# A quarter of the projection unit behind the speculative products, and 2 KB rows for the first block's weights

## The chip, the cores and the metric

The kernel runs on one core of one Trainium2 chip. The metric is the device time of one execution in microseconds (us). Before the change the median of 3 runs is 6864.05 us (6862.68 to 6869.19).

## The reference, cut to what matters

1250 rows of 512 numbers go through a layer norm and ten propagation steps over a graph, and are added back. Then a second layer norm gives `x_t`, and a recurrent cell that chooses one of four weight sets in each step runs over the 1250 rows one after the other:

```python
def step(carry, x_t):
    h, c = carry
    sel_in = jnp.concatenate([h, c, x_t], axis=-1)
    logits = sel_in @ W_sel.T + b_sel
    onehot = jax.nn.one_hot(jnp.argmax(logits, axis=-1), Sx, dtype=x_t.dtype)
    g_all = jnp.einsum('bi,sgi->bsg', x_t, W_ih) + jnp.einsum('bh,sgh->bsg', h, W_hh) + b_ih + b_hh
    g = jnp.einsum('bsg,bs->bg', g_all, onehot)
    h2, c2 = _lstm_activate(g, c)
    return ((h2, c2), h2)
```

Here the batch is 1, `h` and `c` have 512 numbers, `W_ih` is 4 x 2048 x 512 and `W_hh` is 4 x 2048 x 512. No step can begin before the state of the one before it is there.

## The kernel before, in words

Each engine has its own program, written out by hand; semaphores join them. The graph part fills about the first 1230 us. Three parts come behind it.

**The first block's projection.** The products of the inputs with `W_ih` are made ahead of the recurrence, in blocks of 64 rows (`TB`). A block has 64 units of 128 outputs (4 sets x 4 gates x 4 pieces). The units of the first block come in 16 rounds of 4. For each unit SyncE (`sp`) loads 256 KB into one of the 4 slots of `wring`, as 128 partitions x 4 runs of 512 bytes (`load_unit`); TensorE (`pe`) waits for the slot, multiplies 4 times (one for each 128 of the 512 inputs, `k`), waits for its own result (`proj_mm`), and gives the slot back (`wring_free`). VectorE takes the result out of PSUM into `gxb`. ScalarE and GpSimd split the recurrent weights into halves at the same time.

**The recurrence.** 1250 steps. While the steps of one block run, the next block is projected, one unit in each step (the first 1216 steps, `AHEAD`; the last 34 have no unit). In one step:
- TensorE makes the logits from `lx_now`, the cell `c` (`acts`) and the output gate times its weights (`owsel`, `tanc`).
- It goes into one of four *leaves* of a tree of branches (`of_set(guess, guessed)`): a guess of the weight set, read one step before from `pick_row`. In the leaf it makes the recurrent products of three gates with the guessed set (`cell_products`), then reads the next guess into a register, waits for `pick_ready`, reads the true choice `pick` into a register, and compares. Where the guess was right it raises `settled` and makes the fourth gate's products (`output_products`). Where it was wrong, both products are repeated with the chosen set (`repeated`).
- VectorE finds the choice (`choose`: `lmax`, `lmark`, `pick`) from the logits, and makes the new state (`cell`): `hsum` waits for the products and for `settled`, then `gates`, `osum` (it waits for the fourth gate), `cprod`, the new `c`, `osig`, `owsel`, `hparts`. ScalarE makes the tanhs (`acts`, `otan`, `tanc`).
- Behind the leaf TensorE makes the unit: it waits until GpSimd has copied the unit's weights out of the ring (`wcur_set`), and multiplies 4 times `wcur` x `xcur` into `unit_ps`.
- ScalarE takes the unit out of PSUM into `gxb` (`unit_out`), behind `tanc` in its own order. GpSimd waits for `unit_out` before it copies the next unit's weights from `wring` into `wcur`, because there is one `wcur`. SyncE refills the ring.

**The end.** The state's history is transposed and added to the rows.

The order around the change is set by the written program of each engine alone.

Of the kernel before, what the change touches and what calls it, by code (L numbers as in the profile page):

```python
# [5 lines left out]
def gnn_then_selected_lstm(  # L6
# [26 lines left out]
    N, D = x.shape  # L33
# [3 lines left out]
    KC = D // P  # L37
    S = w_sel_x.shape[2]
    G = 4
    SUB = D // P  # L40
# [8 lines left out]
    TB = 64  # L49
# [20 lines left out]
    with ctx:  # L70
# [9 lines left out]
        xT = sb("xT", [P, KC, NP], f32)  # L80
# [62 lines left out]
        wring = sb("wring", [P, SUB, KC, P], f32)  # L143
# [31 lines left out]
        unit_ps = ps[:, 3, 0:TB]  # L175
# [106 lines left out]
        @block.sync  # L282
        def _(sp):

            sp.wait_ge(zero_set, 1)
            sp.dma_start(X[:, 0:RT - 1, :], x[0:(RT - 1) * P, :].rearrange("(t p) d -> p t d", p=P)).then_inc(x_in, 16)
            sp.dma_start(X[0:LAST, RT - 1, :], x[(RT - 1) * P:N, :]).then_inc(x_in, 16)

            sp.wait_ge(zero_set, 2)
            for b in range(2):  # L290
                sp.dma_start(adj[b].rearrange("(p n) -> p n", p=P), Adj1[:, :]).then_inc(adj_zeroed, 16)

            for b in range(2):
                sp.wait_ge(scattered[b], 16 * EIT * (NQ // 2))
            rows = [one[0:NN].rearrange("(t p n) -> p t n", p=P, n=NP) for one in adj]
            for r in range(RT):
                sp.dma_start(Adj1[:, r * NP:(r + 1) * NP], rows[0][:, r, :]).then_inc(adj_in[r], 16)
                if r >= 2:
                    sp.wait_ge(adj_sum, r - 1)
                sp.dma_start(sim[:, r % 2, :], rows[1][:, r, :]).then_inc(adj_in[r], 16)  # L300

            sp.wait_ge(x1_ready, 1)
            sp.dma_start(x1_dram.rearrange("(t p) d -> p t d", p=P), X[:, :, :]).then_inc(x1_out, 16)
            sp.wait_ge(lx_ready, 1)
            sp.dma_start(pick_dram.rearrange("(t p) -> p t", p=P), pick_t[:, :], allow_slow_non_contiguous=True).then_inc(lx_out, 16)

            sp.wait_ge(x1_out, 16)
            sp.wait_ge(graph_free, 1)
            w_units = w_ih.rearrange("p s g (k u n) -> p s g k u n", k=KC, u=SUB)
            order = [0, 1, 3, 2]  # L310

            def load_unit(q, g, u):
                sp.dma_start(wring[:, u, :, :], w_units[:, bass.ds(q % S, 1), order[g], :, u, :].rearrange("p a k n -> p (a k) n")
                             ).then_inc(wring_in[u], 16)

            with sp.Fori(0, S) as q:
                for g in range(G):
                    for u in range(SUB):
                        sp.wait_ge(wring_free, sp.snap(q * (G * SUB) + (g * SUB + u + 1)))
                        load_unit(q, g, u)  # L320
            sp.wait_ge(lx_out, 16)
            sp.dma_start(pick_row[0:1, :], pick_dram.rearrange("(a t) -> a t", a=1)).then_inc(rows_in, 16)
            sp.wait_ge(wring_free, UNITS + SUB)
            for g in range(G):
                for u in range(SUB):
                    if g > 0:
                        sp.wait_ge(wcur_set, (g - 1) * SUB + u + 1)
                    load_unit(sp.snap(0), g, u)
            with sp.Fori(1, (BLOCKS - 1) * S) as q:
                for g in range(G):  # L330
                    for u in range(SUB):
                        sp.wait_ge(wcur_set, sp.snap(q * (G * SUB) + ((g - 1) * SUB + u + 1)))
                        load_unit(q, g, u)

            sp.wait_ge(wcur_set, AHEAD)
            for u in range(SUB):
                sp.wait_ge(wring_in[u], 16 * BLOCKS * SG)

            for t in range(RT):
                b = t % 2  # L340
                if t >= 2:
                    sp.wait_ge(out_sum, SUB * (t - 1))
                sp.dma_start(x1_t[:, b, :], x1_dram[t * P:(t + 1) * P, :]).then_inc(x1_back[b], 16)
            for b in range(2):
                sp.wait_ge(out_done[b], 16 * (RT // 2))
# [552 lines left out]
        def _(pe):  # L898
# [76 lines left out]
            pe.wait_ge(lx_ready, 1)  # L975

            with pe.Fori(0, SG) as q:
                for u in range(SUB):
                    pe.wait_ge(wring_in[u], pe.snap(q * 16 + 16))
                    pe.sem_inc(pieces_seen, 1)  # L980
                    pe.wait_ge(proj_out, pe.snap(q * SUB + (u + 1)))
                    for k in range(KC):
                        last = nc.tensor.matmul(ps[:, 4 + u, 0:TB], wring[:, u, k, :], xT[:, k, 0:TB], start=(k == 0), stop=(k == KC - 1))  # L983
                    last.then_inc(proj_mm, 1)
                    pe.wait_ge(proj_mm, pe.snap(q * SUB + (u + 1)))
                    pe.sem_inc(wring_free, 1)

            for b in range(WB):
                pe.wait_ge(whh_low[b], WIT + 1)
# [1 line left out]
            def logits(n):  # L991
                pe.wait_ge(lx_set, n)
                nc.tensor.matmul(logit_ps, ones[:, 0:1], lx_now[:, :], start=True, stop=False)  # L993
                pe.wait_ge(c_ready, n)
                for k in range(SUB):
                    nc.tensor.matmul(logit_ps, acts[:, 3 * SUB + k:3 * SUB + k + 1], wselT[:, k, :], start=False, stop=False)  # L996
                pe.wait_ge(tanc_ready, n)
                pe.wait_ge(owsel_ready, n)
                for k in range(SUB):
                    last = nc.tensor.matmul(logit_ps, tanc[:, k:k + 1], owsel[:, k, :], start=False, stop=(k == SUB - 1))  # L1000
                last.then_inc(logits_mm, 1)
# [36 lines left out]
            pe.sem_inc(pick_seen, 1)  # L1038
            pe.reg_load(guess_next, pick_row[0:1, 0:1])

            def step(t, n):
                pe.reg_mov(guess, guess_next)

                def guessed(s):
                    logits(n)
                    pe.wait_ge(h_ready, n)
                    cell_products(s, guess_mm)
                    pe.reg_load(guess_next, pick_row[0:1, bass.ds(t + 1, 1)])
                    pe.wait_ge(pick_ready, n)
                    pe.sem_inc(pick_seen, 1)  # L1050
                    pe.reg_load(chosen, pick[0:1, 0:1])
                    with pe.If_eq(chosen, S - s):
                        pe.sem_inc(settled, 1)
                        output_products(s)
# [8 lines left out]

            with pe.Fori(0, AHEAD) as t:
                n = pe.snap(t + 1)
                step(t, n)
                pe.wait_ge(wcur_set, n)
                for k in range(KC):
                    last = nc.tensor.matmul(unit_ps, wcur[:, k, :], xcur[:, k, :], start=(k == 0), stop=(k == KC - 1))  # L1069
                last.then_inc(unit_mm, 1)  # L1070

            with pe.Fori(AHEAD, N) as t:
                step(t, pe.snap(t + 1))

            pe.wait_ge(hist_free, N + 2)
            for t in range(RT):
# [61 lines left out]
```

## Time and profile before

| | us |
|---|---|
| median of 3 runs | 6864.05 |
| the profiled execution | 6865.91 |
| its span | 6864.2 |
| TensorE busy in the span | 6126.8 (89%) |
| VectorE busy in the span | 3617.9 (53%) |
| ScalarE busy in the span | 1804.5 (26%) |
| GpSimd busy in the span | 1685.8 (25%) |

### The profile page before, as it was taken

Reading aid. Unit: us, or ns where it says so; the run is one execution under the profiler, and the core shown is the slowest. Engines: PE = TensorE matmul, PEld = TensorE weight load, DVE = VectorE, ACT = ScalarE, POOL = GpSimd, SP = SyncE. Lnnn points to the kernel's source line nnn. Section 1 sums busy time; section 2 is a strip of 40 time slices with the busy share of each in tenths; the row PEclk is TensorE's granted clock in tenths of the full one; section 3 lists DMA queues with packets and bytes.
Section 4 is the critical chain, followed back from the end, with each engine's and each line's share of the span. In section 5 each row is a group of like instructions: output and inputs, shape, how many; then the busy total and the mean of one; then the engine's idle time right before and its main releaser. Section 6 shows DMA issues by size and latency. Waiting matters only on the chain.

```text
span 6864.2 us, 340774 instructions
## 1 busy us (share of the span) xinstructions
PE 6126.8 (89%) x126674; PEld 4106.7 (60%) x126675; DVE 3617.9 (53%) x19152; ACT 1804.5 (26%) x6561; POOL 1685.8 (25%) x4128
## 2 busy tenths in 40 slices
PE   6727999679999999999999999999999999999986
PEld 3423444566666666666666666666666666666664
DVE  5453111235555556555665555566556665565555
ACT  1001000412233233222332332233333333233321
POOL 5732111412222222222222222222222222222220
PEclk8758999579999999999999999999999999999999
DMA  3220000522222122222222222222222222222210
GB/s 94 1 77 0 0 0 0 177 70 60 60 61 61 57 61 62 58 60 61 64 63 61 62 61 61 60 62 64 61 61 63 64 63 61 60 63 61 61 52 27
DMA packets 715589, 389.97 MB, mean 57 GB/s; under 512 B 47835, under 2 KB 703579, under 8 KB 715296
## 3 DMA queue, kind: packets, MB, share of 16 engines
q1 hardware_dynamic: 684322, 369.66, 18.4%
q0 software_dynamic: 24192, 0.10, 1.1%
q10 hardware_dynamic: 7038, 19.69, 0.9%
q8 instruction: 28, 0.46, 0.0%
q14 instruction: 9, 0.07, 0.0%
HBM read 370.96 MB, written 18.38 MB: 57 GB/s over the span
## 4 chain that ended last, share of the span: by engine, by line
PE 70%; issue 6%; DVE 6%; DMA 0%; DVEq 0%; SPq 0%; POOL 0%; ACT 0%; POOLq 0%
PE ps L1007 33%; PE ps L1069 15%; PE ps L1016 8%; PE ps L1000 5%; PE ps L996 4%; DVE hsum L837 2%; PE ps L993 2%; PE ps L983 2%; DVE osum L845 1%; DVE acts L855 1%; DVE gates L842 1%; DVE osum L848 1%; DVE cprod L851 0%; PE ps L972 0%; DMA wring<-in_w_ih 0%
## 5 line engine op out<-in xcount | busy, mean ns | idle before, releaser
L1007 PE MATMUL ps<-WH,hparts 128*2 128x384 f16 x49760 | 2297.3, 326 | 194.4 <-issue 173.2
L837 DVE TRANSPOSE_TENSOR_REDUCE hsum<-ps 128x12 f32<-128x384 f32 x1250 | 728.8, 583 | 1784.5 <-PE ps L1007 1774.2
L1007 PEld LDWEIGHTS ps<-WH,hparts 128*2 128x2 f16 x49760 | 1042.4, 83 | 1046.7 <-issue 297.0
L1069 PE MATMUL ps<-xcur,wcur 128*128 128x64 f32 x9728 | 1342.8, 281 | 89.1 <-issue 15.1
L1069 PEld LDWEIGHTS ps<-xcur,wcur 128*128 128x128 f32 x9728 | 1179.3, 191 | 276.6 <-issue 213.6
L449 POOL COPY xT<-hfull 128x4 f32 x1250 | 239.5, 192 | 3721.7 <-DVE hfull L866 3721.7
L465 POOL COPY wcur<-wring 128x512 f32<-128x512 f32 x1216 | 743.4, 611 | 449.7 <-ACT gxb L593 447.8
L1016 PEld LDWEIGHTS ps<-WH,hparts 128*2 128x2 f16 x40000 | 596.7, 83 | 359.0 <-issue 316.6
L1016 PE MATMUL ps<-WH,hparts 128*2 128x128 f16 x40000 | 775.4, 219 | 8.6
L578 ACT ACTIVATE gx_now<-gxb 128x16 f32 x1250 | 269.7, 216 | 1832.6 <-DVE pick L831 1709.3
L963 PE MATMUL ps<-O,Adj 128*128 128x512 f16 x3000 | 650.3, 380 | 77.2 <-DVEq L743 77.2
L593 ACT ACTIVATE gxb<-ps,ubias,gscale 128x64 f32 x1216 | 562.2, 462 | 331.9 <-PE ps L1069 252.1
L581 ACT ACTIVATE acts<-gates 128x12 f32<-128x12 f32 x1250 | 265.4, 212 | 1370.6 <-DVE gates L842 1370.6
L963 PEld LDWEIGHTS ps<-O,Adj 128*128 128x128 f16 x3000 | 294.1, 98 | 433.3 <-issue 81.1
L996 PE MATMUL ps<-wselT,acts 128*1 128x4 f32 x10000 | 439.4, 166 | 19.6 <-DVE acts L855 4.4
L1000 PE MATMUL ps<-owsel,tanc 128*1 128x4 f32 x10000 | 428.1, 166 | 0.0
L845 DVE TRANSPOSE_TENSOR_REDUCE osum<-ps 128x4 f32<-128x128 f32 x1250 | 385.6, 308 | 0.2
L749 DVE SCALAR_TENSOR_TENSOR Adj<-ps,Adj 128x512 f32<-128x512 f32 x100 | 69.2, 692 | 582.2 <-PE ps L963 582.2
L996 PEld LDWEIGHTS ps<-wselT,acts 128*1 128x1 f32 x10000 | 319.6, 81 | 57.1 <-DVE acts L855 48.0
L1000 PEld LDWEIGHTS ps<-owsel,tanc 128*1 128x1 f32 x10000 | 326.1, 81 | 30.7
L583 ACT ACTIVATE otan<-osum 128x4 f32<-128x4 f32 x1250 | 256.6, 205 | 264.4 <-DVE osum L848 264.4
L370 POOL DMA_INDIRECT adjacency<-total,where_ x168 | 261.0, 1553 | 129.4 <-issue 81.0
(147 smaller groups left out, 5001.8 us busy)
## 6 DMA issues: line engine op xcount, KB each, us to landing
wring<-in_w_ih SPq DMA_DIRECT2D x1280, 256.0 KB, 2.9
gxb<-in_w_hh ACTq DMA_DIRECT2D x32, 512.0 KB, 4.0
adjacency<-Adj SPq DMA_DIRECT2D x2, 6400.5 KB, 24.7
Adj<-adjacency SPq DMA_DIRECT2D x10, 640.0 KB, 7.3
sim<-adjacency SPq DMA_DIRECT2D x10, 640.0 KB, 6.5
adjacency<-total,where_ POOLq DMA_INDIRECT x168
x_rows<-X SPq DMA_DIRECT2D x1, 2560.0 KB, 8.7
wring<-x_rows SPq DMA_DIRECT2D x10, 256.0 KB, 3.6
```

Source lines behind the costliest of these rows:

```text
L465: pool.tensor_copy(wcur[:, :, :], wring[:, u, :, :]).then_inc(wcur_set, 1)
L578: act.activation(gx_now[:, :], gxb[:, bass.ds(t % (2 * TB), 1), bass.ds(r * (G * SUB) - G * SUB, G * SUB)].rearrange("p t c -> p (t c)"), ...
L581: act.activation(acts[:, 0:3 * SUB], gates[:, :], ACT.Tanh, scale=1.0 / GATE_SCALE).then_inc(acts_ready, 1)
L593: act.activation(gxb[:, bass.ds(((b + 1) % 2) * TB, TB), bass.ds(i, 1)].rearrange("p t c -> p (t c)"), unit_ps, ACT.Identity, scale=gscale ...
L837: dve.tensor_reduce(hsum[:, :], gate_ps.rearrange("p (c q) -> p c q", q=32), AX.X, ALU.add, apply_transpose=True).then_inc(turned, 1)
L845: dve.tensor_reduce(osum[:, 0, :], ogate_ps.rearrange("p (c q) -> p c q", q=32), AX.X, ALU.add, apply_transpose=True).then_inc(oturned, 1)
L963: last = nc.tensor.matmul(ps[:, r % 8, :], M_parts[:, m_part, c, r * P:(r + 1) * P], old[:, o_part, c, :], start=(c == 0 and m_part + o_pa ...
L996: nc.tensor.matmul(logit_ps, acts[:, 3 * SUB + k:3 * SUB + k + 1], wselT[:, k, :], start=False, stop=False)
L1000: last = nc.tensor.matmul(logit_ps, tanc[:, k:k + 1], owsel[:, k, :], start=False, stop=(k == SUB - 1))
L1007: last = nc.tensor.matmul(gate_ps[32 * j:32 * j + 2, :], hparts[:, k, :], WH[:, s * KC + k, part, j, 0:3 * P], start=(k == 0 and part == 0 ...
L1016: last = nc.tensor.matmul(ogate_ps[32 * j:32 * j + 2, :], hparts[:, k, :], WH[:, s * KC + k, part, j, 3 * P:4 * P], start=(k == 0 and part ...
L1069: last = nc.tensor.matmul(unit_ps, wcur[:, k, :], xcur[:, k, :], start=(k == 0), stop=(k == KC - 1))
```

## The change

Three things are moved, and nothing else of what is computed.

```diff
             with sp.Fori(0, S) as q:
                 for g in range(G):
-                    for u in range(SUB):
-                        sp.wait_ge(wring_free, sp.snap(q * (G * SUB) + (g * SUB + u + 1)))
-                        load_unit(q, g, u)
+                    for k in range(KC):
+                        sp.wait_ge(wring_free, sp.snap(q * (G * KC) + (g * KC + k + 1)))
+                        sp.dma_start(wring[:, k, :, :].rearrange("p u n -> p (u n)"),
+                                     w_ih[:, bass.ds(q, 1), order[g], k * D:(k + 1) * D].rearrange("p a n -> p (a n)")
+                                     ).then_inc(wring_in[k], 16)
...
             with pe.Fori(0, SG) as q:
-                for u in range(SUB):
-                    pe.wait_ge(wring_in[u], pe.snap(q * 16 + 16))
-                    pe.sem_inc(pieces_seen, 1)
-                    pe.wait_ge(proj_out, pe.snap(q * SUB + (u + 1)))
-                    for k in range(KC):
-                        last = nc.tensor.matmul(ps[:, 4 + u, 0:TB], wring[:, u, k, :], xT[:, k, 0:TB], start=(k == 0), stop=(k == KC - 1))
-                    last.then_inc(proj_mm, 1)
-                    pe.wait_ge(proj_mm, pe.snap(q * SUB + (u + 1)))
-                    pe.sem_inc(wring_free, 1)
+                for k in range(KC):
+                    for u in range(SUB):
+                        if u == 0:
+                            pe.wait_ge(wring_in[k], pe.snap(q * 16 + 16))
+                            pe.sem_inc(pieces_seen, 1)
+                        if k == 0:
+                            pe.wait_ge(proj_out, pe.snap(q * SUB + (u + 1)))
+                        last = nc.tensor.matmul(ps[:, 4 + u, 0:TB], wring[:, k, u, :], xT[:, k, 0:TB], start=(k == 0), stop=(k == KC - 1))
+                        if k == KC - 1:
+                            last.then_inc(proj_mm, 1)
+                        elif u == SUB - 1:
+                            last.then_inc(wring_free, 1)
+                pe.wait_ge(proj_mm, pe.snap(q * SUB + SUB))
+                pe.sem_inc(wring_free, 1)
...
                 for k in range(SUB):
+                    if k == SUB - 1:
+                        pe.wait_ge(owsel_ready, n)
                     nc.tensor.matmul(logit_ps, acts[:, 3 * SUB + k:3 * SUB + k + 1], wselT[:, k, :], start=False, stop=False)
                 pe.wait_ge(tanc_ready, n)
-                pe.wait_ge(owsel_ready, n)
...
+            def unit_products(first, last):
+                for k in range(first, last):
+                    ins = nc.tensor.matmul(unit_ps, wcur[:, k, :], xcur[:, k, :], start=(k == 0), stop=(k == KC - 1))
+                return ins
...
                     cell_products(s, guess_mm)
+                    if with_unit:
+                        pe.wait_ge(wcur_set, n)
+                        unit_products(0, 1)
                     pe.reg_load(guess_next, pick_row[0:1, bass.ds(t + 1, 1)])
                     pe.wait_ge(pick_ready, n)
...
-                step(t, n)
-                pe.wait_ge(wcur_set, n)
-                for k in range(KC):
-                    last = nc.tensor.matmul(unit_ps, wcur[:, k, :], xcur[:, k, :], start=(k == 0), stop=(k == KC - 1))
-                last.then_inc(unit_mm, 1)
+                step(t, n, True)
+                unit_products(1, KC).then_inc(unit_mm, 1)
```

In the first block a slot of the ring now holds one `k` of four units, loaded in runs of 2 KB. On TensorE, in each leaf of the tree, the rows of the program were these (the names are the tiles above, `[waits ...]` the semaphores):

```order
L1007 MATMUL ps<-WH,hparts 2x384 [waits h_ready]
L1007 MATMUL ps<-WH,hparts 2x384 x31
L1048 ISA
L1048 TENSOR_LOAD pick_row
L1051 TENSOR_LOAD pick [waits pick_ready]
L1052 COMPARE_AND_BRANCH
L1016 MATMUL ps<-WH,hparts 2x128 x32
```

and are now:

```order
L1015 MATMUL ps<-WH,hparts 2x384 [waits h_ready]
L1015 MATMUL ps<-WH,hparts 2x384 x31
L1051 MATMUL ps<-xcur,wcur 128x64 [waits wcur_set]
L1064 ISA
L1064 TENSOR_LOAD pick_row
L1067 TENSOR_LOAD pick [waits pick_ready]
L1068 COMPARE_AND_BRANCH
L1024 MATMUL ps<-WH,hparts 2x128 x32
```

The first product of the unit, with its wait for `wcur_set`, has moved ahead of the two register loads and of the branch. In the first block's projection, TensorE's rows of one round were these:

```order
L981 ISA [waits wring_in0]
L983 MATMUL ps<-xT,wring 128x64 [waits proj_out]
L983 MATMUL ps<-xT,wring 128x64 x3
L981 REGISTER_ALU [waits proj_mm,wring_in1]
L983 MATMUL ps<-xT,wring 128x64 [waits proj_out]
L983 MATMUL ps<-xT,wring 128x64 x3
```

and so on to `wring_in3`; now they are:

```order
L986 REGISTER_ALU
L987 MATMUL ps<-xT,wring 128x64 [waits proj_out]
L987 MATMUL ps<-xT,wring 128x64 [waits wring_in1]
L987 MATMUL ps<-xT,wring 128x64 x3
L987 MATMUL ps<-xT,wring 128x64 [waits wring_in2]
L987 MATMUL ps<-xT,wring 128x64 x3
L987 MATMUL ps<-xT,wring 128x64 [waits wring_in3]
L987 MATMUL ps<-xT,wring 128x64 x3
L979 REGISTER_ALU [waits proj_mm]
```

(with the four first products of the round ahead of the first two rows). The wait for TensorE's own result stands once in a round of 16 products and no more behind every four.

## Rows read from the trace of the kernel before

**Rows 1.** The page's costliest groups: busy us, mean ns of one | idle before

```profile
L1007 PE MATMUL ps<-WH,hparts 128*2 128x384 f16 x49760 | 2297.3, 326 | 194.4 <-issue 173.2
L1069 PE MATMUL ps<-xcur,wcur 128*128 128x64 f32 x9728 | 1342.8, 281 | 89.1 <-issue 15.1
```

**Rows 2.** Timeline of a step with a right guess: start us, us, engine, line

```profile
3003.66 0.47 ACT L593 ACTIVATE gxb<-ps,ubias,gscale 128x64 f32 x1 [0.22 <-issue]
3003.97 1.47 PE L1007 MATMUL ps<-WH,hparts 128*2 128x384 f16 x32
3004.40 0.14 DVE L831 TENSOR_REDUCE pick<-lmark 1x1 int32<-1x4 f32 x1
3004.46 0.61 POOL L465 COPY wcur<-wring 128x512 f32<-128x512 f32 x1 [0.47 <-ACT gxb L593]
3005.34 0.46 PEld L1016 LDWEIGHTS ps<-WH,hparts 128*2 128x2 f16 x32 [0.30 <-issue]
3005.49 0.58 DVE L837 TRANSPOSE_TENSOR_REDUCE hsum<-ps 128x12 f32<-128x384 f32 x1 [0.94 <-PE ps L1007]
3006.10 1.10 PE L1069 MATMUL ps<-xcur,wcur 128*128 128x64 f32 x8
3007.01 0.21 ACT L586 ACTIVATE tanc<-acts 128x4 f32<-128x4 f32 x1
3007.54 0.46 ACT L593 ACTIVATE gxb<-ps,ubias,gscale 128x64 f32 x1 [0.33 <-PE ps L1069]
3007.74 1.47 PE L1007 MATMUL ps<-WH,hparts 128*2 128x384 f16 x32
3008.17 0.61 POOL L465 COPY wcur<-wring 128x512 f32<-128x512 f32 x1 [0.39 <-ACT gxb L593]
```

**Rows 3.** Timeline of the step before it, where the choice came last

```profile
3000.73 0.15 DVE L831 TENSOR_REDUCE pick<-lmark 1x1 int32<-1x4 f32 x1
3001.72 0.58 DVE L837 TRANSPOSE_TENSOR_REDUCE hsum<-ps 128x12 f32<-128x384 f32 x1 [0.84 <-PEq L1053]
```

**Rows 4.** Timeline of a step with a wrong guess

```profile
3011.96 0.14 DVE L831 TENSOR_REDUCE pick<-lmark 1x1 int32<-1x4 f32 x1
...
3013.52 1.47 PE L1007 MATMUL ps<-WH,hparts 128*2 128x384 f16 x32 [0.52 <-issue]
3015.11 0.58 DVE L837 TRANSPOSE_TENSOR_REDUCE hsum<-ps 128x12 f32<-128x384 f32 x1 [3.01 <-PE ps L1007]
3015.36 1.10 PE L1069 MATMUL ps<-xcur,wcur 128*128 128x64 f32 x8
3016.63 0.20 ACT L586 ACTIVATE tanc<-acts 128x4 f32<-128x4 f32 x1
3016.94 0.46 ACT L593 ACTIVATE gxb<-ps,ubias,gscale 128x64 f32 x1
3017.36 1.47 PE L1007 MATMUL ps<-WH,hparts 128*2 128x384 f16 x32
```

**Rows 5.** Single lines, whole loop: duration ns min/median/max, first and last start

```profile
L465 POOL COPY wcur<-wring x1216: 611/611/618, 1440.5 to 6672.8; 128x512 f32<-128x512 f32 x174
L1053 PEldq EVENT_SEMAPHORE  x922: 51/51/51, 1444.9 to 6679.6; - x185
```

**Rows 6.** The same of TensorE's sequencer, in one step (3003.9 to 3005.4)

```profile
L1048 PEldq FUSED_REGOPS  x1: 37/37/37, 3004.2 to 3004.2; - x1
L1048 PEldq TENSOR_LOAD <-pick_row x1: 308/308/308, 3004.2 to 3004.2; - x1
L1050 PEldq EVENT_SEMAPHORE  x1: 51/51/51, 3004.6 to 3004.6; - x1
```

**Rows 7.** The first block's projection: groups, timeline, busy time by window

```profile
L983 PE MATMUL ps<-xT,wring 128*128 128x64 f32 x512 | 125.7, 427 | 55.7 <-DMA wring<-in_w_ih 20.9 <-PE ps L983 20.6 <-DVE gxb L799 14.2
...
1431.75 1.97 PE L983 MATMUL ps<-xT,wring 128*128 128x64 f32 x8 [0.43 <-PE ps L983]
...
1300.00:1400.00 100.00, 77.62 (x317) 70.47 (x317) 15.36 (x40) 35.26 (x75) 37.20 (x48) 0.50 0.56 170
```

**Rows 8.** Window of steps without a unit: PE busy first, the clock third from last

```profile
6720.00:6820.00 100.00, 72.55 (x2050) 42.78 (x2042) 54.52 (x300) 18.23 (x87) 8.25 (x42) 1.00 0.00 0
```

More of the change, by code:

```diff
@@ L1039, in _, with step @@
             pe.reg_load(guess_next, pick_row[0:1, 0:1])
-            def step(t, n):
+            def unit_products(first, last):
+                for k in range(first, last):
+                    ins = nc.tensor.matmul(unit_ps, wcur[:, k, :], xcur[:, k, :], start=(k == 0), stop=(k == KC - 1))
+                return ins
+            def step(t, n, with_unit):
                 pe.reg_mov(guess, guess_next)
@@ L1065, in _ @@
                 n = pe.snap(t + 1)
-                step(t, n)
-                pe.wait_ge(wcur_set, n)
-                for k in range(KC):
-                    last = nc.tensor.matmul(unit_ps, wcur[:, k, :], xcur[:, k, :], start=(k == 0), stop=(k == KC - 1))
-                last.then_inc(unit_mm, 1)
+                step(t, n, True)
+                unit_products(1, KC).then_inc(unit_mm, 1)
             with pe.Fori(AHEAD, N) as t:
-                step(t, pe.snap(t + 1))
+                step(t, pe.snap(t + 1), False)
             pe.wait_ge(hist_free, N + 2)
```

## The prediction, made before the changed kernel was run

> **What bounds the kernel now.** I read the page first. Its costliest groups are TensorE's recurrent products and the unit, 2297.3 and 1342.8 us [rows 1], but a busy engine need not be the one that sets the end, so I went on to one step of the recurrence in the timeline.
>
> How long is a step? The copy of a unit's weights stands once in each step that has a unit: 1216 times, the first at 1440.5, the last at 6672.8 us [rows 5]. That is 5232.3 / 1215 = 4.306 us a step. `settled` is raised outside a repeat only, 922 times [rows 5], so 922 steps have a right guess and 294 a wrong one. From product start to product start a step takes 3007.74 - 3003.97 = 3.77 us where the guess is right [rows 2] and 3017.36 - 3013.52 = 3.84 us from the repeated products on where it is wrong [rows 4]; the repeat itself comes on top.
>
> What ends last in a right step? The products start at 3003.97 and end at 3005.44. `hsum` starts 0.05 later, `tanc` 1.52 after `hsum` (3005.49 to 3007.01), and the next products at 3007.74 wait for the new state. This chain of VectorE and ScalarE takes the whole period. TensorE's fourth gate and unit (3006.10 to 3007.20) stand beside it and end in time for the logits. So the unit is hidden: taking 0.26 us of it elsewhere has little to win. Two things arrive just in time. The choice (`pick`) ends at 3004.54, and its use begins at 3005.34, 0.80 later, 0.10 before the products end [rows 2]. In the step of rows 3 it came later, and there `hsum` waited for `settled`: it started at 3001.72, 0.84 after `pick` was ready at 3000.88 [rows 3]. And the unit's weights: the copy runs from 3004.46 to 3005.07 [rows 2], 1.1 us after the products start, because it waits for ScalarE to empty the unit before. Nobody feels that today: the unit begins at 3006.10.
>
> **The part that decides: the wait for the weights now stands ahead of the choice.** In the leaf, TensorE's sequencer now meets, in this order: 64 product instructions, one unit product that waits for `wcur_set`, the load of the next guess, the wait for `pick`, its load, the branch, `settled`. Is a register load held while an earlier engine instruction still waits for its semaphore? For TensorE no row shows it, because before the change none of its instructions waited with a register load close behind. ScalarE shows it. Its unit instruction at L593 is prepared by two register operations. In the right step the unit ends at 3007.20 and L593 starts 0.34 later, at 3007.54 [rows 2]. In the wrong step the unit ends at 3016.46, but L593 starts only at 3016.94, 0.48 later and 0.31 after `tanc` has started at 3016.63 [rows 4]. `tanc` waits there for the new `c`, and the register operations behind it did not begin before it had gone. I take TensorE's sequencer to do the same.
>
> [...]
>
> With the load held, a new loop closes from copy to copy, and I add it up from its links:
> - end of the copy to the unit product: 0.05, as from the products' end to `hsum` (3005.44 to 3005.49) [rows 2]; four instructions to hand over, not shown, 0 to 0.10, I take 0.03, since 64 were gone by 3004.2 after the start at 3003.97 [rows 2, 6].
> - from the register operation at L1048 to the wait for `pick` at L1050: 3004.2 to 3004.6, 0.4 to 0.5 with the load of 308 ns in it [rows 6]; I take 0.47.
> - from there to `hsum`: 0.84 less some 0.04 for the wait itself, 0.80 [rows 3].
> - `hsum` to `tanc` 1.52 [rows 2], `tanc` to the start of L593 0.31 [rows 4], L593 0.46 [rows 2].
> - its end to the next copy: 3008.00 to 3008.17, 0.17, in three steps of four; 3004.13 to 3004.46, 0.33, in one of four, where GpSimd's loop turns [rows 2]; mean 0.21. The copy: 0.61 [rows 5].
>
> Sum: 0.05 + 0.03 + 0.47 + 0.80 + 1.52 + 0.31 + 0.46 + 0.21 + 0.61 = 4.46 us for a right step, against 3.77. The path through TensorE is no longer than that: the fourth gate's weights come 0.15 before `hsum` (3005.34 against 3005.49), 0.62 of products behind them, then 0.85 of unit (three quarters of 1.10) and 0.34 to L593, so L593 could start 1.66 to 1.7 after `hsum` against 1.83 by `tanc`. The state is ready 2.25 after `hsum` (3005.49 to 3007.74), so products start about 0.85 before the copy's end and are over in time.
>
> A wrong step has `pick` to the repeated products in place of the 0.80: 3012.10 to 3013.51, 1.41, less 0.06, 1.35; and repeated products to `hsum` 1.60 (3013.52 to 3015.11) [rows 4]. Sum: 0.05 + 0.03 + 0.47 + 1.35 + 1.60 + 1.52 + 0.31 + 0.46 + 0.21 + 0.61 = 6.61 us.
>
> Mean: (922 x 4.46 + 294 x 6.61) / 1216 = 4.98, less 4.306, times 1216: **+820 us**. The least that the links' bounds allow is 0.16 a step less (0.40 for 0.47, no hand-over time, 0.17 for the copy's start, 0.02 on the rest): +625. The most is about 0.14 more: +990.
>
> **The other parts.** The 0.26 us of the quarter itself (a quarter of 1.03 to 1.10) stand in the time in which TensorE waits for the choice and cost nothing: in the held loop the fourth gate's weights still come 0.15 before `hsum`, as now. Moving the wait for `owsel` drops one sequencer instruction ahead of the last four logit products: 0 to 0.08 a step, but `pick` would be ready about 0.3 before it is asked for, so 0. The last 34 steps have no quarter. [...]
>
> The first block: 512 products make 125.7 us with 55.7 us idle before them [rows 7]. Behind each four products stands a wait of 0.43 for TensorE's own result [rows 7]. 48 of 64 go: 48 x 0.43 = 20.6 us. TensorE is alone on the path there: VectorE's part and the halves' split end sooner or lie beside it. Longer runs may bring the first slot sooner, out of 20.9 us that were waited for DMAs, of which I count 1.5 (0 to 12). A slot is free a whole round before its use, so nothing is late next. Together -22 us, between 0 and -33. [...]
>
> **Sum.** 6865.9 + 820 - 22 = 7664 in the profiled execution's own time, which is 1.9 us above the median: **7662 us**.
>
> **The rivals.**
> [...]
> [...]
> [...]
>
> **How the numbers follow.** My forecast 83%, rival 1 9%, rival 2 7%, rival 3 1%. The forecast's own range is 7470 to 7830, from its bounds of +625 and +990 with -22; I give it 95% within, which makes 79%. [...] About 0.2% (14 us) is what a measurement of this kernel tells from no change. Slower: all of forecast, rival 1 and rival 3, less a little: 0.92. Rival 2 makes faster 0.07 and the same 0.01.
>
> **What would show it.** Right: `hsum` waits for TensorE's sequencer (the `settled` line) in nearly every step, and no more for products; the quarter's weight load starts 0.05 after the copy's end; the copy starts about 0.2 after L593's end; a right step takes 4.4 to 4.5 us, a wrong one 6.6; in the first block 16 idle gaps in place of 64. [...]

## The result, and the profile after

| | before | after |
|---|---|---|
| median, us | 6866.62 (6862.68 to 6872.74, 4 runs) | 7784.03 (7781.11 to 7799.22, 4 runs) |
| ratio | 1 | 1.134 (95%: 1.132 to 1.1359) |
| span of the profiled execution | 6864.2 | 7779.4 |
| mean granted clock of TensorE in it (1.00 is full speed) | 0.955 | 0.939 |

13.4% slower: +917 us, where +798 was forecast (7662 us, range 7470 to 7830). Three views answer to the rows ahead of the prediction. First the timeline of a step with a right guess (it answers to [rows 2]; start us, us, engine, line):

```profile
3008.97 1.47 PE L1015 MATMUL ps<-WH,hparts 128*2 128x384 f16 x32
3009.17 0.61 POOL L467 COPY wcur<-wring 128x512 f32<-128x512 f32 x1 [0.17 <-ACT gxb L595]
3009.36 0.15 DVE L833 TENSOR_REDUCE pick<-lmark 1x1 int32<-1x4 f32 x1
3010.37 0.30 PEld L1051 LDWEIGHTS ps<-xcur,wcur 128*128 128x128 f32 x2 [0.33 <-issue]
3011.01 0.46 PEld L1024 LDWEIGHTS ps<-WH,hparts 128*2 128x2 f16 x32 [0.34 <-issue]
3011.09 0.58 DVE L839 TRANSPOSE_TENSOR_REDUCE hsum<-ps 128x12 f32<-128x384 f32 x1 [1.58 <-PEq L1069]
3012.61 0.20 ACT L588 ACTIVATE tanc<-acts 128x4 f32<-128x4 f32 x1
3012.93 0.46 ACT L595 ACTIVATE gxb<-ps,ubias,gscale 128x64 f32 x1
3013.34 1.47 PE L1015 MATMUL ps<-WH,hparts 128*2 128x384 f16 x32
```

The copy ends at 3009.78. `pick` is ready at 3009.51 and TensorE does not read it yet. The products are over at 3010.44, and `hsum` waits another 0.65 us for `settled`. Then the sequencer's instructions of the same step (they answer to [rows 6]; duration ns, start):

```profile
L1064 PEldq FUSED_REGOPS  x1: 37/37/37, 3009.8 to 3009.8; - x1
L1064 PEldq TENSOR_LOAD <-pick_row x1: 308/308/308, 3009.9 to 3009.9; - x1
L1066 PEldq EVENT_SEMAPHORE  x1: 51/51/51, 3010.3 to 3010.3; - x1
L1069 PEldq EVENT_SEMAPHORE  x1: 51/51/51, 3010.9 to 3010.9; - x1
```

The register operation starts when the copy ends, although the quarter's own weight load does not start until 3010.37. Of the 1216 steps with a unit it starts 50 to 52 ns after the copy's end in 1215; the exception is the first step, whose copy had ended long before. Third, the waits between 2000 and 6000 us (engine and line, waited for: us in total, times, longest), after and before:

```profile
DVE hsum L839 <- PEq L1069: 867.5, 526, 2.3
```

```profile
DVE hsum L837 <- PEq L1053: 7.6, 9, 0.9
```

In that window `hsum` waited in 594 steps with a right guess, 526 times for `settled` and 68 times for the products. All 68 steps ran partly at the lower clock that is shown below; at a clock of 1.00 every right step waited for `settled`, as forecast.

The length of a step comes from the copies, as in [rows 5]:

```profile
L467 POOL COPY wcur<-wring x1216: 609/609/614, 1406.4 to 7589.5; 128x512 f32<-128x512 f32 x174
```

(7589.5 - 1406.4) / 1215 = 5.089 us a step against 4.306: +952 us. The first block gives 34 back: its first copy of the recurrence starts at 1406.4 in place of 1440.5. And something that stood in no term, windows of the kernel after (PE busy first, the granted clock third from last), and of before:

```profile
2001.00:2005.00 4.00, 4.00 (x72) 2.18 (x73) 1.59 (x8) 0.68 (x2) 0.96 (x3) 0.57 0.23 66
...
1600.00:6600.00 5000.00, 4380.48 (x96073) 2891.55 (x96072) 2499.54 (x13770) 1275.15 (x4918) 948.45 (x2967) 0.97 0.18 52
```

```profile
1600.00:6600.00 5000.00, 4718.38 (x113992) 3263.90 (x113992) 2952.09 (x16318) 1516.52 (x5828) 1130.55 (x3516) 1.00 0.21 61
```

Before, the clock stays at 1.00 between 1600 and 6600 us. After, it falls to 0.50 again and again, in 101 stretches with a median of 3.4 us, 345 us in all of that time. The step at 2001.42 shows what this does; its products take 2.72 us for 1.47, and `osum` has to wait for the fourth gate:

```profile
2001.42 2.72 PE L1015 MATMUL ps<-WH,hparts 128*2 128x384 f16 x32
...
2005.44 0.32 DVE L847 TRANSPOSE_TENSOR_REDUCE osum<-ps 128x4 f32<-128x128 f32 x1 [0.47 <-PE ps L1024]
```

### The profile page after: what moved, and what is told of

The parts are those of the page before. It is cut to its first block, busy times and chain, and to the rows that moved or that the text cites. A ratio compares the mean times of both kernels' runs of the same rounds, so it can differ in the third digit from the quotient of the medians.

```text
span 7779.4 us, 338260 instructions
## 1 busy us (share of the span) xinstructions
PE 6591.1 (85%) x126674; PEld 4263.9 (55%) x126675; DVE 3627.7 (47%) x19152; ACT 1799.4 (23%) x6561; POOL 1678.8 (22%) x4128
## 4 chain that ended last, share of the span: by engine, by line
PE 27%; DVE 23%; issue 16%; PEld 9%; PEldq 5%; ACT 3%; DMA 0%; DVEq 0%; POOL 0%; POOLq 0%; SPq 0%
PE ps L1015 18%; DVE hsum L839 7%; PEld ps L1015 5%; PE ps L1051 4%; DVE osum L847 3%; ACT tanc L588 3%; PEld ps L1051 2%; DVE hparts L871 2%; DVE acts L857 2%; DVE osum L850 2%; DVE hfull L868 2%; DVE gates L844 2%; PE ps L1024 2%; PEldq L1067 1%; PEldq L1064 1%
## 5 line engine op out<-in xcount | busy, mean ns | idle before, releaser
L1015 PE MATMUL ps<-WH,hparts 128*2 128x384 f16 x49760 | 2425.9, 339 | 315.7 <-issue 248.6
L1015 PEld LDWEIGHTS ps<-WH,hparts 128*2 128x2 f16 x49760 | 1068.6, 85 | 1171.1 <-issue 391.6
L1051 PE MATMUL ps<-xcur,wcur 128*128 128x64 f32 x9728 | 1632.2, 291 | 23.7 <-issue 7.0
L1051 PEld LDWEIGHTS ps<-xcur,wcur 128*128 128x128 f32 x9728 | 1292.1, 193 | 651.9 <-issue 484.3
L1024 PEld LDWEIGHTS ps<-WH,hparts 128*2 128x2 f16 x40000 | 606.3, 84 | 428.0 <-issue 375.7
L595 ACT ACTIVATE gxb<-ps,ubias,gscale 128x64 f32 x1216 | 556.3, 457 | 145.1 <-PE ps L1051 8.7
L1005 PE MATMUL ps<-wselT,acts 128*1 128x4 f32 x10000 | 512.3, 166 | 77.5 <-DVE acts L857 69.9
L1005 PEld LDWEIGHTS ps<-wselT,acts 128*1 128x1 f32 x10000 | 343.2, 81 | 177.8 <-DVE acts L857 108.1
L1000 PE MATMUL ps<-lx_now,ones 128*1 128x4 f32 x2500 | 239.2, 166 | 136.5 <-issue 84.8
```

The lines of the kernel that those rows point to most:

```text
L595: act.activation(gxb[:, bass.ds(((b + 1) % 2) * TB, TB), bass.ds(i, 1)].rearrange("p t c -> p (t c)"), unit_ps, ACT.Identity, scale=gscale ...
L1015: last = nc.tensor.matmul(gate_ps[32 * j:32 * j + 2, :], hparts[:, k, :], WH[:, s * KC + k, part, j, 0:3 * P], start=(k == 0 and part == 0 ...
L1024: last = nc.tensor.matmul(ogate_ps[32 * j:32 * j + 2, :], hparts[:, k, :], WH[:, s * KC + k, part, j, 3 * P:4 * P], start=(k == 0 and part ...
L1051: ins = nc.tensor.matmul(unit_ps, wcur[:, k, :], xcur[:, k, :], start=(k == 0), stop=(k == KC - 1))
```

## The experiments

Twelve kernels were measured beside the two. The last two columns of this table are worked out from the records of each kernel's profiled execution, between 1600 and 6600 us: the median time from the products' first weight load to the register operation ahead of the loads, and the time at a granted clock of 0.50; for the rest of it the clock is 1.00.

| kernel | us | register operation after products' start, us | at a clock of 0.50, us |
|---|---|---|---|
| before | 6866.62 | 0.187 | 0 |
| after | 7784.03 | 0.869 | 345 |
| wait_only | 7845.99 | 1.061 | 273 |
| product_only | 7024.37 | 0.194 | 0 |
| quarter_late | 7008.45 | 0.187 | 0 |
| split_copy | 7313.89 | 0.625 | 14 |
| filler | 7698.12 | 0.881 | 72 |
| early_copy | 7738.66 | 0.832 | 184 |
| copy_first | 7921.15 | 0.318 | 440 |
| proj_only | 6834.29 | 0.188 | 0 |
| no_quarter | 6917.46 | 0.188 | 0 |
| nq_shift4 | 6833.64 | 0.187 | 0 |
| leaf_only | 7826.23 | 0.869 | 345 |
| two_banks | 6811.22 | 0.187 | 0 |

The runs were made in four sets. The kernel before, run again in each, had medians of 6866.62, 6863.0, 6859.91 and 6860.4 us, so a difference between kernels of two sets is uncertain by some 7 us. The ratios are against the kernel before of the same set.

**The wait without the product.**

```diff
                     if with_unit:
                         pe.wait_ge(wcur_set, n)
-                        unit_products(0, 1)
...
-                unit_products(1, KC).then_inc(unit_mm, 1)
+                unit_products(0, KC).then_inc(unit_mm, 1)
```

> The changed kernel with the wait for the unit's weights still in the leaf, ahead of the register loads, but with all four quarters' products behind the leaf, as before. My theory: the held sequencer makes the loss and not the product, so the step stays at 5.0 to 5.1 us and the time at 7700 to 7830 us; hsum still starts about 1.3 us after the copy's end. Rival (the product itself, in TensorE's queue or on the engine, makes the loss): the time falls to about 6833 us, ratio 0.995.

7845.99 us, ratio 1.1427 (1.141 to 1.1445). This is just above the range of 7700 to 7830. The wait alone makes the whole loss, so the product is not needed for it; taking the product out of the leaf even costs 62 us more. The longer unit behind the leaf is a likely reason, not a shown one. One thing this run cannot tell: with no product behind it, the wait for `wcur_set` stands in the trace on the sequencer's own register operation (which starts 38 ns after the copy's end), and in the changed kernel it stands on the product. That a waiting product holds the sequencer is seen in the changed kernel itself and in split_copy, where the register operation came 50 to 52 ns after the copy's end in 1215 and in 1214 steps of 1216.

**The product without the wait.**

```diff
                     cell_products(s, guess_mm)
+                    if with_spare:
+                        nc.tensor.matmul(ps[:, 6, 0:TB], ones[:, :], ident[:, 0:TB], start=True, stop=True)
                     pe.reg_load(guess_next, pick_row[0:1, bass.ds(t + 1, 1)])
```

> The kernel proj_only with one fp32 product of the quarter's shape in each leaf ahead of the register loads, from constants into a spare bank and without a wait; the whole unit stays behind the leaf. Its counterpart is wait_only, 7846 us. My theory: a product that waits for nothing does not hold the sequencer, so the register operation starts within 0.25 us of the recurrent products' start, settled comes as before, and hsum waits for the products. The fourth gate's products come up to 0.3 us later behind it, of which some 0.1 to 0.2 reaches osum: 1216 x 0.1 = 120 us at most, so 6834 to 6960 us. Rival (the product in the queue ahead of the loads holds them until it starts, 1.5 us after the products' start): hsum waits for settled in nearly every step and the time passes 7700 us.

7024.37 us, ratio 1.0241 (1.0227 to 1.0255). The loads are not held (0.194 us), so a product that stands queued and waits for no semaphore is no obstacle. The cost is 190 us and not 120 at most. The timeline of one step shows where most of it arises:

```profile
3005.33 0.43 PE L1056 MATMUL ps<-ident,ones 128*128 128x64 f32 x2
...
3005.70 0.62 PE L1023 MATMUL ps<-WH,hparts 128*2 128x128 f16 x32
3006.07 0.17 DVE L844 TENSOR_TENSOR gates<-hsum,gx_now 128x12 f32<-128x12 f32 x1
...
3006.37 0.32 DVE L847 TRANSPOSE_TENSOR_REDUCE osum<-ps 128x4 f32<-128x128 f32 x1
```

`osum` starts 0.30 after `gates` here. Over the 1216 steps it starts 0.22 after it in the mean, and 0.09 in proj_only: 0.13 x 1216 = 158 of the 190 us. So a product of the quarter's shape in the leaf is not free even where nothing is held.

**The quarter behind the read of the choice.** In quarter_late the quarter with its wait stands between the load of `pick` and the branch:

```diff
                     cell_products(s, guess_mm)
-                    if with_unit:
-                        pe.wait_ge(wcur_set, n)
-                        unit_products(0, 1)
...
                     pe.reg_load(chosen, pick[0:1, 0:1])
+                    if with_unit:
+                        pe.wait_ge(wcur_set, n)
+                        unit_products(0, 1)
```

> The changed kernel with the quarter and its wait moved behind both register loads, just ahead of the branch; a quarter still stands beside the recurrent products' end, three quarters behind the leaf. My theory: the reads of the choice are no longer held by the copy, so the large loss goes; the quarter still comes ahead of the fourth gate's products on TensorE and costs what product_only showed, 0.16 us a step, because osum comes later: 6834 + 190 = 7024 us, up to 30 less because the unit behind the leaf is a quarter shorter, so 6990 to 7030. If the copy ends after the load of the choice (they come together, 1.1 us after the products' start), some more. Rival (once the hold is gone the quarter fills idle time and costs nothing): 6834 us.

7008.45 us, ratio 1.0215 (1.02 to 1.0231), as expected. Some 776 us of the changed kernel's loss hang on the place of these three lines.

**A shorter copy.**

```diff
-                        pool.tensor_copy(wcur[:, :, :], wring[:, u, :, :]).then_inc(wcur_set, 1)
+                        pool.tensor_copy(wcur[:, 0, :], wring[:, u, 0, :]).then_inc(wcur_first, 1)
+                        pool.tensor_copy(wcur[:, 1:KC, :], wring[:, u, 1:KC, :]).then_inc(wcur_set, 1)
```

> The changed kernel with the copy of the unit's weights in two instructions: first the quarter that the leaf needs, then the other three; the leaf waits for the first, the rest of the unit for the second. My theory: the loop from copy to copy sets the period, and its link 'copy' (0.61 us) becomes that of 128 numbers a partition. From 0.61 for 512 and 0.20 for 4 (the lx_now operation) that is about 0.30, so 0.31 a step less: 1216 x 0.31 = 377 us, 7784 - 377 = 7407 us (7350 to 7480); the register operation starts 0.05 after the first copy's end. Rival (the step is set by something else, for instance by the time TensorE needs for the quarter and what is behind it): 7700 or more.

7313.89 us, ratio 1.0663 (1.0646 to 1.0679): 470 us less, not 377. The first copy is the 0.29 us it was taken for:

```profile
L468 POOL COPY wcur<-wring x1216: 291/291/297, 1398.3 to 7122.0; 128x128 f32<-128x128 f32 x174
```

The register operation starts 50 to 52 ns after the end of this first copy in 1214 steps, so the copy is a link of the loop that sets the period. The traces of the two kernels, without the first two steps of the loop, account for 461 of the 470 us. Steps that ran wholly at a clock of 1.00 became shorter: right ones from 4.474 to 4.195 us in the mean, wrong ones from 6.589 to 6.262, which is 353 us over all steps. The steps that ran partly at 0.50 stood 112 us above the mean of their kind in the changed kernel and 4 here (the time at 0.50 fell from 345 to 14 us of 5000), which is 108 more.

**A filler for the clock.**

```diff
                         unit_products(0, 1)
+                        nc.tensor.matmul(ps[:, 6, 0:TB], wcur[:, 0, :], xcur[:, 0, :], start=True, stop=True)
```

> The changed kernel with one more fp32 product of the quarter's shape in the leaf, right behind the quarter, into a spare bank. Between the quarter and what follows TensorE idles 0.25 us (right guess, median) or 0.85 us (wrong guess) in the changed kernel; the added product of 0.26 us fills that. [...] With the gap filled there are under 40 such stretches and the time falls by 50 to 150 us, to 7630 to 7730 us. Rival (the gaps don't matter to the clock, or the clock doesn't matter to the time): the time stays within 20 us of 7784, or rises by up to 120 us because the fourth gate's products start later behind the filler.

7698.12 us, ratio 1.1219 (1.1202 to 1.1237): 86 us less with more work, within the 50 to 150 expected. Between 1600 and 6600 us the clock stands at 0.50 in 21 stretches, 72 us in all, against 101 and 345 in the changed kernel; that TensorE's idle gaps make it fall was a guess, and no run shows the cause; the hold of the sequencer stays (0.881). So the falls of the clock have a price of about 86 x 345 / (345 - 72) = 109 us in proportion, an estimate. The traces agree: steps wholly at a clock of 1.00 are as long as in the changed kernel (4.481 and 6.588 us in the mean against 4.474 and 6.589), and the steps partly at 0.50 stand 31 us above that in place of 112.

**The copy earlier, twice.** In early_copy GpSimd waits for `unit_mm` in place of `unit_out`, and TensorE waits in the leaf for `unit_out` too. (Not shown: `unit_mm` starts one higher, so that the first copy can go, and ScalarE's wait counts one more.)

```diff
-                        pool.wait_ge(unit_out, n)
+                        pool.wait_ge(unit_mm, n)
...
+                        pe.wait_ge(unit_out, n)
                         pe.wait_ge(wcur_set, n)
                         unit_products(0, 1)
```

> The changed kernel with the quarter in the leaf, but GpSimd copies the next unit's weights as soon as TensorE has finished the unit (it waits for unit_mm, not for unit_out), and TensorE waits in the leaf for unit_out and for the copy. The waits and the quarter keep their place ahead of the register loads. My theory: what costs is only that the copy ends late. The unit ends at about 3007.20 in a step whose next products start at 3007.74 (rows 2), so the copy would end at about 3008.0 and unit_out comes at 3008.0, 0.3 after the products' start, well before the products' end: the sequencer is not held beyond the products, the step goes back to about 4.3 us, and the time to 6833 us, or up to 130 more if the quarter delays the read of the choice by up to 0.1 in right steps. Rival (a wait or a product ahead of the loads costs by its place, whenever it is satisfied): over 7000 us.

7738.66 us, ratio 1.127 (1.1254 to 1.1285). My expectation failed by the place of the copy:

```profile
3004.54 1.47 PE L1015 MATMUL ps<-WH,hparts 128*2 128x384 f16 x32
3004.59 0.61 POOL L467 COPY wcur<-wring 128x512 f32<-128x512 f32 x1
```

I had left out GpSimd's own order: the copy of the state stands ahead of it and waits for `hfull`, so it ends 0.66 after the products' start and still holds the loads. In copy_first the copy goes ahead of that in three steps of four:

```diff
                         pool.tensor_copy(wcur[:, :, :], wring[:, u, :, :]).then_inc(wcur_set, 1)
+                        if u > 0:
+                            keep_state(pool.snap(t - 1), t)
                         next_logits(t, n)
-                        keep_state(t, n)
+                    keep_state(t, n)
```

> The kernel early_copy once more, but with GpSimd's operations in another order in three steps of four: the copy of the next unit's weights now comes ahead of the copy of the state (xT), which in early_copy held it until the state was there, so that it ended 0.66 us after the products' start. In the fourth step, where GpSimd's loop turns, the order is still that of early_copy. TensorE's program is that of early_copy. My theory: the waits in the leaf cost only where they are satisfied late. The unit ends 0.79 us before the products' start, so in three steps of four the copy ends 0.1 before it, unit_out comes about 0.1 after it, the sequencer is not held, and what is left is the cost of the product that product_only showed (7024 us); one step in four costs what it costs in early_copy (7739 us): 0.75 x 7024 + 0.25 x 7739 = 7203 us, 7120 to 7290. Rival (a wait and a product at this place cost by the place): 7700 or more.

7921.15 us, ratio 1.1559 (1.1532 to 1.1586). By its time this is the rival's number; by its profile it is not the rival. The hold is mostly gone (median 0.318, and `hsum` waits for `settled` 271 times between 2000 and 6000 us in place of 571 in early_copy), but VectorE has become slow where the copy now stands. The state's product `hfull`, first in copy_first, then in early_copy (duration ns min/median/max):

```profile
L870 DVE TENSOR_TENSOR hfull<-osig,tanc x1250: 161/464/608, 1410.2 to 7846.2; 128x4 f32<-128x4 f32 x179
```

```profile
L868 DVE TENSOR_TENSOR hfull<-osig,tanc x1250: 161/163/164, 1415.7 to 7712.7; 128x4 f32<-128x4 f32 x179
```

On top come 440 us at a clock of 0.50. In steps wholly at 1.00 copy_first's right steps are a little longer than those of early_copy (4.540 us in the mean against 4.483) and its wrong ones shorter (6.246 against 6.596), together 50 us less over all steps. The steps partly at 0.50 stand 251 us above that, and 61 in early_copy, which is more than the gain; what made the clock fall so often was not tested. So the pair does not show that a satisfied wait at this place is free in time; it shows that it hardly holds the sequencer. A version with two `wcur` buffers would show the rest; it wasn't tried.

**The first block alone.** proj_only is the kernel before with the new loads and rounds only.

> The kernel before with the first block's 2 KB rows and new order of products alone; the recurrence is that of before. My theory: the two parts of the change are independent, and the first block's stage gives what it gave in the changed kernel, 34 us (1436.1 - 1402.0 at the first copy of the recurrence): 6866.6 - 34 = 6833 us, ratio 0.995. It has 16 idle gaps in place of 64. Rival: part of the 34 us comes from the rest of the change, or is given back later (the ring is filled for the second block 34 us earlier beside the weights' last loads): then 6840 or more.

6834.29 us, ratio 0.9955 (0.9941 to 0.9968). leaf_only is the complement:

> The changed kernel with the first block's loads and products as before the change. My theory: the parts are independent, 7784 + 34 = 7818 us (7800 to 7835). Rival (the first block's part helps or hurts the recurrence, or the place of the instructions in the program matters here as between no_quarter and nq_shift4): over 30 us away from that.

7826.23 us, ratio 1.1414 (1.1396 to 1.1433), within its range. The first block's part is worth 29 us alone (6834.29 against 6863.0, the kernel before of its set), and 7826 - 7784 = 42 us when it is taken away from the changed kernel, 51 by the ratios. So the parts add up to within some 10 to 20 us, and whether the rest is more than the difference between sets is open.

**The moved wait for owsel.** no_quarter is the changed kernel with the whole unit behind the leaf:

```diff
-                    if with_unit:
-                        pe.wait_ge(wcur_set, n)
-                        unit_products(0, 1)
...
-                unit_products(1, KC).then_inc(unit_mm, 1)
+                pe.wait_ge(wcur_set, n)
+                unit_products(0, KC).then_inc(unit_mm, 1)
```

> The changed kernel with the whole unit behind the leaf again; the new first block and the moved wait for owsel stay. My theory: the quarter with its wait in the leaf makes all of the loss, so this stands at the time of the first block's part alone, 6833 us, or up to 5 less if the moved wait takes one sequencer instruction off the way to the choice. Rival: the moved wait for owsel is part of the loss (it blocks the sequencer ahead of the last four logit products while owsel comes late): then 6860 or more.

6917.46 us, ratio 1.0079 (1.0066 to 1.0093). The expectation of 6833 failed, and the number is the rival's (6860 or more), though not for its reason, as the next run shows. It is 83 us more than proj_only, from which it differs by the place of one wait. The logits come later, as the waits between 2000 and 6000 us show, first in no_quarter, then in proj_only:

```profile
DVE lmax L828 <- PE ps L1008: 154.6, 531, 0.5
```

```profile
DVE lmax L828 <- PE ps L1007: 34.9, 184, 0.3
```

They come later because the sequencer needs longer to hand over the unit's eight product instructions (9728 in 1216 steps [rows 1], two for each of its four fp32 products): 0.279 us (median) between the register operations on both sides of them, against 0.081. The products are the same, in the same place of the step. What differs is that each leaf has one instruction less, so the unit stands four instructions earlier in the program. nq_shift4 puts four instructions once ahead of the loop:

```diff
+            for _ in range(4):
+                pe.sem_inc(moved_by, 1)
```

> The kernel no_quarter with four increments of an unused semaphore put once ahead of the recurrence, on TensorE. With the wait for owsel moved, each of the four leaves has one instruction less, so the unit behind the leaves stands four instructions earlier in TensorE's program than in proj_only; the four increments put it back. In no_quarter the sequencer needs 0.279 us (median) between the register operation ahead of the unit and the one behind it, where proj_only needs 0.081 for the same eight products. My theory: this comes from where the instructions stand in the program, and it makes the 83 us between the two kernels: here the gap goes back to about 0.08 us and the time to 6834 us, or most of the way. Rival: the moved wait itself delays the logits, or what the sequencer meets at that moment does: the gap and the 6917 us stay.

6833.64 us, ratio 0.9963 (0.9949 to 0.9976), and the gap is 0.081 again. So the moved wait costs and gives nothing, as predicted; the address of the code does, and 83 us are won or lost by it. The changed kernel itself does not suffer: there the sequencer needs 0.078 us from the branch over six products to the next register operation, while wait_only needs 0.251 over its eight at the same place, which is likely a part of its 62 us.

**A faster kernel than both.** The waits of the first block's rounds, 0.91 us each for VectorE, pointed to two sets of PSUM banks:

```diff
-                        last = nc.tensor.matmul(ps[:, 4 + u, 0:TB], ...
+                            last = nc.tensor.matmul(ps[:, 4 * (1 - half) + u, 0:TB], ...
...
-                pe.wait_ge(proj_mm, pe.snap(q * SUB + SUB))
-                pe.sem_inc(wring_free, 1)
```

> The kernel proj_only with the first block's rounds in two sets of four PSUM banks in turn, so that TensorE no longer waits 0.91 us in each round until VectorE has emptied the banks, and no longer waits for its own result; the slot of the last k is given back by VectorE. My theory: 15 of the 16 gaps of 0.91 us go, -14 us: 6834 - 14 = 6820 us. [...] Rival 2 (the gaps come back as waits for the ring's transfers): 6834.

6811.22 us, ratio 0.9926 (0.9913 to 0.994), 23 less than proj_only, or 20 by the ratios, where 14 were expected. The idle time for VectorE falls from 12.8 to 2.3 us and that for the ring rises from 20.0 to 23.5; the clock of the stage stays at 0.50. The group between 1260 and 1400 us:

```profile
L996 PE MATMUL ps<-xT,wring 128*128 128x64 f32 x512 | 112.1, 422 | 25.9 <-DMA wring<-in_w_ih 23.5 <-DVE gxb L809 2.3
```

That accounts for 9 us (1.7 of busy time and 7 of idle time), less than the 14 expected: a part of the gaps came back as waits for the ring, as rival 2 has it. From the first product of the stage to its last it takes 119.3 us in place of 127.7. The rest of the difference lies where nothing was changed: the first product starts 4.1 us earlier, and from the first copy of the recurrence to the last it takes 9.7 us less, 3.9 of them in the first step. That this comes from the change is not shown.

## Why the prediction was right

**The held sequencer** (ScalarE's rows 2 and 4 carried it over to TensorE; in the step of rows 4 `tanc` starts at 3016.628 and the first of L593's two register operations, 0.103 us each, at 3016.635): right. The register operation follows the copy's end by 0.05 us, in the changed kernel and, with a copy shorter by 0.32, in split_copy, where the period shortens with it. The product without the wait holds nothing (product_only), the wait without the product costs as much (wait_only), and the same wait and product behind the read of the choice cost 776 us less (quarter_late). Rival 1, that the sequencer goes on to the register loads while the product waits, is refuted by the changed kernel's own trace: the wait stands on the product there, and the register operation behind it never started before the copy's end. It gave 6980 us, and 7784 were measured.

**The links of the loop.** Measured medians against the sum: end of the copy to the register operation 0.051 (0.08 was taken, with 0.03 for handing over); from there to the wait for `pick` 0.468 (0.47); from there to `hsum` 0.642 + 0.156 = 0.80 (0.80); `hsum` to `tanc` 1.52 (1.52); L595's end to the next copy 0.164 (0.17), and 0.48 in the mean where GpSimd's loop turns (0.33). The sums were means over the four steps of that loop, so they answer to means: over the steps that ran wholly at a clock of 1.00 a right step takes 4.474 us (4.46) and a wrong one 6.589 (6.61).

**The recurrence's mean, the term that was too small.** 5.089 us a step against 4.98: 0.109 x 1216 = 133 us. The steps that ran wholly at a clock of 1.00 give 7 of the 133 (922 x 0.014 - 294 x 0.021). The first two steps of the loop, 12.1 and 10.4 us at a clock of 0.50 but for 3.4 us of them, give 14; the kernel before has such steps too, its first takes 12.4 us. The other 189 steps that ran partly at 0.50 stand 112 us above the mean of their kind. That this excess goes when the falls of the clock go was seen in filler and in split_copy. The forecast's sum has no term for the clock: it takes 1.00 throughout, an estimate from a stretch with TensorE busy 72.55 us of 100 at 1.00 [rows 8], while the forecast step would have it busy for 84% (0.73 x 4.3 + 1.1 = 4.2 of 4.98 us). By that row the share of busy time gave no reason for a fall. Rival 3, the fall of the clock, had its chance of 1% for a fall to 0.50 through the whole loop and 9000 us; it came for 345 of 5000 us. Why the clock fell when it did is open.

**The quarter itself at nothing.** In the changed kernel nothing speaks against it: wait_only, without the quarter in the leaf, is not faster. Rival 2 (6842 us) took it that the choice is read at its old time and that `osum` has time to spare; product_only and quarter_late show that it has not. With the quarter behind the read of the choice the change still costs 148 us (7008.45 against 6860.4 in its set), where rival 2 had a gain of 22.

**The wait for owsel at nothing:** right, but only with the place of the code held fixed.

**The first block.** -34 us in the trace, -22 predicted, just past the lower bound of -33. The stage's products, to be held against [rows 7]:

```profile
L987 PE MATMUL ps<-xT,wring 128*128 128x64 f32 x512 | 113.7, 423 | 34.0 <-DMA wring<-in_w_ih 20.3 <-DVE gxb L801 13.7
```

The 48 waits for the own result went, 20.6 us. The wait for DMAs stayed (20.3 against 20.9), so the 1.5 us taken for it, an estimate for the longer runs that no row shows, did not come. What was missing:

```profile
1290.89 7.08 PE L987 MATMUL ps<-xT,wring 128*128 128x64 f32 x32 [0.91 <-DVE gxb L801]
```

32 instructions in a row take 7.08 us, where four times eight take 4 x 1.97 = 7.88 [rows 7]. Besides its idle time each of the three waits cost 0.27 us of busy time: 0.8 us a round, 13 us in 16 rounds (125.7 less 113.7 is 12). 20.6 + 13 is the 34. The clock is 0.50 from 1300 to 1400 us before and after.

**The sum.** 6864.2 + 952 - 34 = 7782, against a span of 7779.4.

## What to carry to other kernels

Before a wait is moved ahead in an engine's program, list the sequencer's work behind it (loads, branches, increments) and ask when the semaphore really comes: here the copy ended 1.03 us before the unit's products at the end of the step [rows 2], and was the last to come for the same wait in the step's middle. Where work is to fill a pause that ends in a branch, put it behind the last register load, and check whether what follows it on the engine has time to spare (quarter_late: 7008 us in place of 7784, and still 148 more than the kernel before of its set). A difference of a per cent between two versions of a loop with branches can be the place of its code (83 us of 6917 in no_quarter); shift the code once before a cause is named.

## What the runs showed of the hardware that was not expected

- TensorE's granted clock fell from 1.00 to 0.50 in the midst of a loop that kept it 88% busy (4380.48 of 5000 us), and did not in one with 94% (before) or 95% (quarter_late). Share alone does not order the kernels: copy_first, 86% busy, spent 440 us at 0.50, early_copy, 87%, 184 us, and wait_only, 82%, 273 us.
- Where the same code stands in TensorE's program decides whether eight products are handed over in 0.081 or 0.279 us (nq_shift4 against no_quarter).
- Two VectorE operations on 128 x 4 numbers did not end before GpSimd's copy of 128 x 512 in SBUF, once they met it: in copy_first `hfull` 683 times and `acts` 217 times, ended a median of 15 ns after the copy, up to 0.6 us for 0.163 (four `acts` that started within 4 ns of the copy's start were not slowed). Not every operation is held: `owsel`, 128 x 16 numbers, ran 64 times within the same copy in its usual 0.168 us, and `pick`, on one partition, 1005 times in the kernel before in 0.145. What tells them apart was not tested.
- TensorE's register operations pass products that are queued but wait for nothing (0.187 us after the first of 64 instructions), but not a product that waits for a semaphore: behind the waiting quarter it came 0.05 us after the awaited copy's end, in 1215 steps of 1216, and 0.5 us before the quarter's own weight load in the step shown.
